# Row one-hots of the expert lists: from three engines to GpSimd and ScalarE

## The chip, the cores and the metric

The kernel runs on one core of one Trainium2 chip. The metric is device time in microseconds of one launch; lower is better. The engines are called as in the profile: PE (TensorE), DVE (VectorE), ACT (ScalarE), POOL (GpSimd) and SP (SyncE, which issues transfers).

## What is computed

One block of a graph network followed by a mixture-of-experts block, for 6250 nodes of 512 features. Cut to what matters:

```python
# graph part
agg   = segment_sum(xn[src], dst)            # 106250 edges
h     = xn @ W_self + b + (agg / deg) @ W_neigh
x     = x + prelu(layernorm(h)) + xn
# expert part, on t = layernorm(x)
top_vals, top_idx = top_k(t @ gate.T, 2)     # 16 experts
h     = silu(einsum('td,efd->tef', t, w1))   # averaged per expert over its own rows
y     = einsum('ef,edf->ed', mean_e(h), w2)
x     = x + sum_k softmax(top_vals)_k * y[top_idx_k]
```

Every node picks two experts; an expert's hidden layer is averaged over the nodes that picked it. The kernel therefore sorts the 2 x 6250 picks into lists, one stretch of 128-row blocks ("slots", 114 in all) for each expert, gathers the rows by these lists, and runs the first expert layer on them.

## The kernel before

The nodes are 49 tiles of 128 rows (the last has 106). Each engine has its own program, written out by hand; semaphores order them. In order of time:

- **First phase** (to 207 us): normalise, project, write a table to HBM.
- **Neighbour sums** (to about 1311 us): GpSimd gathers table rows by edges (L617), ACT makes one-hots, PE sums them (L960), and DVE finishes one tile after the other in `gnn` (normalise twice, activation, residual; L1339 to L1369). PE turns each finished tile and multiplies it with the gate (L976, L861), about three tiles behind.
- **Lists** (about 1285 to 1373 us): the stretch that the change touches.
- **Expert loop** (to about 1585 us): GpSimd gathers the rows of each slot (L633), PE turns and multiplies them (L1064, L1053, L1055), DVE and ACT reduce and activate.
- **Output**: expert outputs mixed and stored.

The lists are made in two batches, 32 tiles and 17 tiles (`BATCH`). For each batch DVE runs `route(n)`: two best experts of each row, and running counts over the tiles; PE adds the counts of the rows below (`place`); and DVE runs `rows_to(n)`: the position of each row in its expert's list, split into `lof` (position modulo 128) and `hif` (block). The last instruction of `rows_to(n)` (L1475) gives the signal `i_row`, so `i_row` is 1 after the first batch and 2 after the second.

For each tile t and pick k a **row one-hot** `hots_lo[:, k * 49 + t, :]` is wanted: a 128x128 tile in f16 that holds, at column `lof`, the row's number. There are 98 of them. DVE makes one with one instruction, ACT with two:

```python
dve.tensor_scalar(hots_lo[:, k * TILES + t, :], iota16, lof[:, k, t:t + 1], token[:, t:t + 1], ALU.is_equal, ALU.mult)   # L1481
act.activation(gap[:, n % 4, :], iota16, ACT.Abs, bias=lof_less[:, k, t:t + 1])                                         # L761
act.activation(hots_lo[:, k * TILES + t, :], gap[:, n % 4, :], ACT.Relu, bias=token[:, t:t+1], scale=token_less[:, t:t+1])   # L771
```

Before the change ACT makes those of tiles 0 to 23 (48), 16 of them before it copies the last turned tile (`take_turned`, L729); DVE makes those of tiles 24 to 31 (16) between the last tile of `gnn` and `route(1)`, and those of tiles 32 to 48 (34) behind L1501, before it waits for `e_base` (two small products of PE, L1022 and L1023) and reads them in L1504.

Then DVE makes the **block one-hots** `hots_hi` in seven wide compares (L1515), each followed by a signal `i_lo`; PE multiplies the two kinds for all 98 (L1033), seven groups of 14, after it has waited once for all of ACT's one-hots (`i_low`). Ten small steps on DVE (L1518 to L1523) and a turn on PE (L1037) give the index list `idx2` (L1528), for which GpSimd waits before its first L633.

GpSimd's program has nothing between its last L617 and its first L633. Later, after its last gather, it computes the mixing weights (L641, L644) while DVE adds hidden rows (L1545). In the first phase it computes small scale factors (L587 to L599).

Of the kernel before, what the change touches and what calls it, by code (L numbers as in the profile page):

```python
# [4 lines left out]
P = 128  # L5
# [3 lines left out]
TILES = -(-N // P)  # L9
# [35 lines left out]
EPS = 1e-5  # L45
CREDIT = UNROLL
SPLIT_AT = 20
LOW_ACT = 24
LOW_FIRST = 16
BATCH = ((0, 32), (32, 17))  # L50
LATE = STEPS - TILES
# [45 lines left out]
def build(nc, x, src, dst, w_self, b_self, w_neigh, gamma, beta, alpha, gate_t, w1_t, w2_t, out):  # L97
    f32, f16, bf16, i32 = mybir.dt.float32, mybir.dt.float16, mybir.dt.bfloat16, mybir.dt.int32
    ALU = mybir.AluOpType
# [5 lines left out]
    with ctx:  # L105
        def sem(name):
            return ctx.enter_context(nc.semaphore(name))
# [4 lines left out]
        def sb(name, shape, dt=f32):  # L112
            return ctx.enter_context(nc.sbuf_tensor(name, shape, dt))
# [32 lines left out]
        pick = sb("pick", [P, EXPERTS])  # L146
        token = sb("token", [P, BLOCKS * BLOCK])
        iota16 = sb("iota16", [P, P], f16)
        token_less = sb("token_less", [P, LOW_ACT])
        kbase = sb("kbase", [EXPERTS, EXPERTS])  # L150
        valid = sb("valid", [P, 1])
        nowhere = sb("nowhere", [P, 1])
# [89 lines left out]
        def wide_of(words):  # L242
# [9 lines left out]
        hots_hi, hots_lo = (spread_of[:, n * 2 * TILES * P:(n + 1) * 2 * TILES * P].rearrange("p (j n) -> p j n", j=2 * TILES)  # L252
                            for n in range(2))
# [6 lines left out]
        def cut_o(words):  # L260
            lists_at[0] += words
            assert lists_at[0] <= RING * D
            return old[:, 2 * (lists_at[0] - words):2 * lists_at[0]].bitcast(f32)

        def per_pick(words):
            return words.rearrange("p (k t) -> p k t", k=2)

        posf, hif, lof, lof_less, kb = (per_pick(cut_o(2 * TILES)) for _ in range(5))
# [56 lines left out]
        d_x1, d_x2, d_t2, d_xt = [sem(f"d_{n}") for n in ("x1", "x2", "t2", "xt")]  # L325
        d_lg, d_mask, d_pos, d_x2st, d_zero = [sem(f"d_{n}") for n in ("lg", "mask", "pos", "x2st", "zero")]
        i_row, i_lo, i_low, i_map, i_met, i_turn, i_idx = [sem(f"i_{n}") for n in ("row", "lo", "low", "map", "met", "turn", "idx")]
        i_free, i_gap = sem("i_free"), sem("i_gap")

        e_cnt, e_n, e_base, e_reach, e_list, e_done = [sem(f"e_{n}") for n in ("cnt", "n", "base", "reach", "list", "done")]  # L330

# [207 lines left out]
        def _(pool):  # L539
            ln = Count(pool, p_link, 0)  # L540
            loose = dict(allow_small_or_imprecise_dtypes=True)
# [8 lines left out]
                                       pattern=[[-1, P]], channel_multiplier=1))  # L550
            pool.iota(bounds[:, :], pattern=[[P, TILES - 1]], base=P, channel_multiplier=0, **loose)
            pool.iota(kvals[:, :], pattern=[[1, STEPS]], base=0, channel_multiplier=0, **loose).then_inc(s_const, 1)
            pool.iota(token_less[:, :].rearrange("p t -> p t"), pattern=[[-P, LOW_ACT]], base=-1, channel_multiplier=-1, **loose)
            pool.memset(onesh[:, :], 1.0)
            pool.memset(kilo[:, :], SCALE)
            pool.memset(zero[:, :], 0.0)
# [5 lines left out]
                      channel_multiplier=1, **loose)  # L562
# [5 lines left out]
                               pattern=[[1, EXPERTS + 1]], channel_multiplier=-1)  # L568
            pool.affine_select(out=before16[:, :], in_=ones16[:, :], compare_op=ALU.is_gt, fill=0.0, base=0,
                               pattern=[[1, P]], channel_multiplier=-1)  # L570
            pool.affine_select(out=shift[:, :], in_=ones[0:EXPERTS, 0:EXPERTS + 1], compare_op=ALU.is_equal, fill=0.0,
                               base=-1, pattern=[[1, EXPERTS + 1]], channel_multiplier=-1).then_inc(s_const, 1)
# [37 lines left out]
            for g in range(GROUPS):  # L610
# [4 lines left out]
                for w in range(GT):  # L615
                    t = GT * g + w
# [2 lines left out]
                        in_offset=bass.IndirectOffsetOnAxis(ap=idx_all[:, t:t + 1], axis=0)).then_inc(c_g[g % GRING], 16)  # L619


            pool.wait_ge(d_zero, 16)
            pool.wait_ge(d_t2, TILES)
            pool.wait_ge(d_x2st, 16 * (1 + TILES))
# [15 lines left out]
            for k, pickd in enumerate((first, second)):  # L640
                last = pool.tensor_tensor(mixw[:, k, :, :], pickd[:, :, :], wide(k), ALU.mult)  # L641
# [7 lines left out]
        def _(act):  # L649
# [74 lines left out]
            def take_turned(i):  # L724
                r = rows_of(i)
                act.wait_ge(d_t2, i + 1)
                if i >= 2:
                    act.wait_ge(d_lg, i - 1)
                act.copy(x2t[:, i % 2, :, :, 0:r], chunks16(bank16(4), r)).then_inc(d_xt, 1)  # L729
# [22 lines left out]
            steps(act, body)  # L752


            picks = [(t, k) for t in range(LOW_ACT) for k in range(2)]

            def gaps(n):
                t, k = picks[n]
                if n >= 4:
                    act.wait_ge(i_low, n - 3)  # L760
                act.activation(gap[:, n % 4, :], iota16[:, :], ACT.Abs, bias=lof_less[:, k, t:t + 1]).then_inc(i_gap, 1)  # L761

            def lows(first, last):
                gaps(first)
                gaps(first + 1)
                for n in range(first, last):
                    t, k = picks[n]
                    if n + 2 < last:
                        gaps(n + 2)
                    act.wait_ge(i_gap, n + 1)  # L770
                    act.activation(hots_lo[:, k * TILES + t, :], gap[:, n % 4, :], ACT.Relu, bias=token[:, t:t + 1],  # L771
                                   scale=token_less[:, t:t + 1]).then_inc(i_low, 1)
# [1 line left out]
            act.wait_ge(i_row, 1)  # L774
            lows(0, LOW_FIRST)
            take_turned(TILES - 1)
            lows(LOW_FIRST, len(picks))
            act.wait_ge(d_x2st, 16 * (1 + TILES))
            for i in range(TILES - SUMS, TILES):
                cleared = act.copy(slots[:, i, :], zero[:, :])  # L780
# [55 lines left out]
        def _(pe):  # L836
# [188 lines left out]
            pe.matmul(ps[:, 3, 128:128 + SLOTS], ones[0:EXPERTS + 1, :], reach[:, :], start=True, stop=True).then_inc(e_list, 1)  # L1025

            pe.matmul(ps[:, 4, :], zero16[:, 0:P], zero16[:, 0:D], start=True, stop=True, skip_group_check=True)
            pe.wait_ge(i_low, 2 * LOW_ACT)
            for turn_no, n in enumerate(reversed(range(MAPS))):
                pe.wait_ge(i_lo, turn_no + 1)  # L1030
                for j in range(n * MAPPED, (n + 1) * MAPPED):
                    block = j % TILES // BLOCK
                    last = pe.matmul(ps[0:SLOTS, 4, block * P:(block + 1) * P], hots_hi[:, j, 0:SLOTS], hots_lo[:, j, :],  # L1033
                                     start=False, stop=True, skip_group_check=True)
# [49 lines left out]
            for c in range(FF // P):  # L1084
                for e in range(EXPERTS):
                    last = pe.matmul(ps[:, 7, c * EXPERTS + e:c * EXPERTS + e + 1], sums[:, e, c * P:(c + 1) * P], ones[:, 0:1],
                                     start=True, stop=True)
            last.then_inc(g_sum, 1)
            pe.wait_ge(g_diag, 1)
            for e in range(EXPERTS):  # L1090
                if e % 4 == 0:
                    pe.wait_ge(g_w2[e // 4], 16 * 4)
                for c in range(FF // P):
                    last = pe.matmul(ps[0:EXPERTS, 0, :], diag[:, c, e, :], w2[:, e, c, :],
                                     start=e == 0 and c == 0, stop=e == EXPERTS - 1 and c == FF // P - 1)
# [31 lines left out]
        def _(dve):  # L1127
# [94 lines left out]
            def stats_of(i):  # L1222
                r = rows_of(i)
                dve.wait_ge(a_x[i % UNROLL], 16 * (i // UNROLL + 1))
                return dve.bn_stats(stats[0:r, i % HALF, :], xin[0:r, i % UNROLL, :])
# [68 lines left out]
            for i in part_tiles(0):  # L1294
                last = stats_of(i)
# [6 lines left out]
            for i in range(TILES):  # L1302
                turned_low(i)
                for j in (HALF + 2 * i, HALF + 2 * i + 1) if i < HALF // 2 else ():
                    last = stats_of(j)
# [4 lines left out]
                for j in (UNROLL + 2 * (i - HALF // 2), UNROLL + 2 * (i - HALF // 2) + 1) if HALF // 2 <= i < HALF else \  # L1310
                        (i + UNROLL,) if i >= HALF and i + UNROLL < TILES else ():
                    q = j // HALF
                    last = stats_of(j)
# [161 lines left out]
                dve.tensor_copy(hif[:, :, at], hii[:, :, at]).then_inc(i_row, 1)  # L1475
                dve.wait_ge(i_row, n + 1)

            def lows(tiles):
                for t in tiles:
                    for k in range(2):  # L1480
                        dve.tensor_scalar(hots_lo[:, k * TILES + t, :], iota16[:, :], lof[:, k, t:t + 1], token[:, t:t + 1],  # L1481
                                          ALU.is_equal, ALU.mult)

            ln = Count(dve, v_link, count)
            route(0)
            gnn(LAST - 1, HALF - 1)
# [1 line left out]
            dve.wait_ge(i_free, 1)  # L1488
            rows_to(0)
            gnn(LAST, 0, TAIL, tail=True)  # L1490
            lows(range(LOW_ACT, BATCH[0][1]))
            route(1)
            rows_to(1)

# [4 lines left out]
            ln.link(dve.tensor_reduce(es[0:EXPERTS, 1:2], steps49[:, :], X, ALU.add))  # L1499
            dve.tensor_scalar(kbase[:, :], before[0:EXPERTS, 0:EXPERTS], es[0:EXPERTS, 1:2], None, ALU.mult).then_inc(e_n, 1)  # L1500
            dve.tensor_tensor(top[:, 1, :], top[:, 1, :], top[:, 0, :], ALU.subtract).then_inc(g_ex, 1)  # L1501
            lows(range(BATCH[1][0], TILES))
            dve.wait_ge(e_base, 1)
            ln.link(dve.tensor_copy(kslot, ps[:, 3, 0:EXPERTS]))  # L1504
            dve.tensor_copy(es[0:E1, 2:3], ps[0:E1, 3, 64:65])
# [63 lines left out]
            for k, copies in ((0, (2, 4)), (1, (3, 5)), (6, (7,))):  # L1569
                ln.link(dve.tensor_copy(part(k), w))  # L1570
                for c in copies:
                    last = dve.tensor_copy(part(c), part(k))
# [7 lines left out]
            for c in range(FF // P):  # L1580
                last = dve.tensor_tensor(diag[:, c, :, :], same,
                                         ps[:, 7, c * EXPERTS:(c + 1) * EXPERTS].unsqueeze(2).to_broadcast([P, EXPERTS, EXPERTS]),
                                         ALU.mult)
# [58 lines left out]
```

## Time and profile before

| | |
|---|---|
| time, median of 3 runs | 1687.58 us (1685.5 to 1687.65) |
| profiled execution: its time | 1686.77 us |
| profiled execution: its span | 1685.0 us |
| busy share PE / DVE / ACT / POOL | 72% / 61% / 53% / 59% |
| chain that ended last | PE 39%, POOL 24%, issue 16%, DVE 9%, DMA 7% |

The span is the time from the first to the last instruction of one execution; the time is measured around it. Busy shares are averages over the whole span, and the stretch of the lists is some 5% of it.

### The profile page before, as it was taken

To read this page: it belongs to the slowest core of one execution; us is meant where nothing else is said; L and a number is where in the kernel's file an instruction comes from. 1 tells how busy PE (TensorE), PEld (TensorE's weight loads), DVE (VectorE), ACT (ScalarE), POOL (GpSimd) and SP (SyncE) were. 2 spreads that over 40 slices of the span, in tenths; PEclk is the share of its full clock that TensorE was granted. 3 is DMA by queue.
4 is the path that set the end of the run, shared out by engine and by line. 5 is a ranking of instruction groups with operands and counts; after the bars stand their busy time and mean duration, and the time that the engine had idled before them with its cause. 6 is when DMAs were issued, how large, how long until landed. Compare 5 with 4: busy or idle time off the path is not lost.

```text
span 1685.0 us, 37100 instructions
## 1 busy us (share of the span) xinstructions
PE 1217.9 (72%) x7688; PEld 644.5 (38%) x7696; DVE 1028.5 (61%) x2918; ACT 886.9 (53%) x1932; POOL 992.6 (59%) x1193
## 2 busy tenths in 40 slices
PE   4989899999665555665565546666677159999876
PEld 2545444444322222222222222234444146777612
DVE  6676235546666665657566655655658966666626
ACT  3455445555644444444444444446667838888402
POOL 2223277676777777777777777777776025555200
PEclk9999999999988888778878897799999669999885
DMA  5445277777888887888888888778877526666547
GB/s 194 141 139 166 108 219 252 243 250 225 265 265 268 264 245 237 280 260 296 261 281 279 285 279 275 240 237 249 246 233 219 216 80 201 199 200 205 192 167 275
DMA packets 141638, 384.99 MB, mean 228 GB/s; under 512 B 22911, under 2 KB 23041, under 8 KB 141509
## 3 DMA queue, kind: packets, MB, share of 16 engines
q0 software_dynamic: 75840, 248.18, 48.9%
q1 hardware_dynamic: 62392, 130.43, 21.8%
q10 hardware_dynamic: 3276, 4.97, 0.9%
q8 instruction: 43, 0.70, 0.2%
q14 instruction: 87, 0.70, 0.1%
HBM read 323.78 MB, written 59.72 MB: 228 GB/s over the span
## 4 chain that ended last, share of the span: by engine, by line
PE 39%; POOL 24%; issue 16%; DVE 9%; DMA 7%; POOLq 2%; SPq 2%; ACT 1%; DVEq 0%; ACTq 0%
POOL work L617 24%; PE ps L861 13%; PE ps L960 10%; PE ps L1053 6%; DMA work<-table,work 4%; PE ps L1064 3%; PE ps L1055 3%; POOLq L612 2%; PE ps L1113 1%; SPq L525 1%; DMA work<-in_w_t 1%; DMA work<-in_x 1%; PE ps L907 1%; DVE slots L1515 1%; PE ps L934 1%
## 5 line engine op out<-in xcount | busy, mean ns | idle before, releaser
L617 POOL DMA_INDIRECT work<-table,work x832 | 828.4, 996 | 295.6 <-issue 239.8
L960 PE MATMUL ps<-work 128*128 x2056 | 574.6, 431 | 345.0 <-DMA work<-table,work 329.5
L960 PEld LDWEIGHTS ps<-work 128*128 128x128 f16 x2056 | 216.4, 106 | 589.9 <-issue 445.3
L715 ACT ACTIVATE work<-work,ones 128x512 f16<-128x512 f16 x259 | 185.3, 715 | 325.7 <-PE ps L963 325.2
L709 ACT ACTIVATE work<-iota_row,work 128x128 f16<-128x128 f32 x1040 | 331.3, 390 | 31.6 <-ACT work L715 23.9
L861 PE MATMUL ps<-wparts,slots 128*128 128x512 f16 x1176 | 274.1, 383 | 12.2 <-DVE slots L1251 12.2
L1339 DVE TENSOR_SCALAR inv<-ps 128x1 f32 (+2 forms) x49 | 7.7, 158 | 336.6 <-PE ps L963 331.9
L633 POOL DMA_INDIRECT slots<-x_d,betab x114 | 107.8, 946 | 161.8 <-PE ps L1064 83.9
L861 PEld LDWEIGHTS ps<-wparts,slots 128*128 128x128 f16 x1176 | 115.8, 99 | 139.8 <-DVE slots L1251 14.7
L1053 PE MATMUL ps<-work,wparts 128*128 x456 | 156.1, 382 | 2.2 <-ACT wparts L801 2.0
L801 ACT COPY wparts<-ps 128x1024 f16<-128x1024 f16 x114 | 115.3, 1012 | 59.8 <-PE ps L1064 59.1
L1055 PE MATMUL ps<-work,wparts 128*128 x456 | 125.0, 274 | 0.0
L1553 DVE TENSOR_REDUCE work<-ps 128x256 f32<-128x512 f32 x114 | 78.7, 691 | 41.4 <-PE ps L1055 40.3
L963 PEld LDWEIGHTS ps<-onesh,work 128*128 128x128 f16 x1028 | 68.3, 102 | 76.5 <-issue 28.5
L729 ACT COPY wparts<-ps 128x1024 f16<-128x1024 f16 (+1 forms) x49 | 49.4, 1009 | 81.3 <-PE ps L976 80.2
L721 ACT ACTIVATE slots<-ps,wscale 128x512 f32<-128x512 f32 (+1 forms) x49 | 33.6, 686 | 103.0 <-PE ps L861 103.0
L1545 DVE TENSOR_TENSOR slots<-slots,work 128x256 f32 x114 | 52.8, 464 | 39.2 <-issue 24.5
L1064 PE MATMUL ps<-identh,slots 128*128 128x128 f16 x912 | 70.8, 221 | 5.1 <-DMA slots<-x_d,betab 5.1
L1064 PEld LDWEIGHTS ps<-identh,slots 128*128 128x128 f16 x912 | 61.4, 99 | 20.3 <-issue 5.3
L681 ACT ACTIVATE work<-ps 128x512 f16<-128x512 f32 (+1 forms) x49 | 29.2, 596 | 75.7 <-PE ps L861 75.7
L587 POOL TENSOR_SCALAR var<-mv 128x4 f32<-128x4 f32 x11 | 2.5, 228 | 108.3 <-DVE mv L1233 108.3
L963 PE MATMUL ps<-onesh,work 128*128 128x1 f16 x1028 | 64.1, 166 | 0.0
(283 smaller groups left out, 1577.5 us busy)
## 6 DMA issues: line engine op xcount, KB each, us to landing
work<-in_x SPq DMA_DIRECT2D x96, 256.0 KB, 2.8
work<-in_w_t SPq DMA_DIRECT2D x48, 512.0 KB, 7.6
work<-table,work POOLq DMA_INDIRECT x832
table<-work SPq DMA_DIRECT2D x48, 256.0 KB, 2.0
x_d<-work SPq DMA_DIRECT2D x48, 256.0 KB
x_d<-slots SPq DMA_DIRECT2D x48, 256.0 KB
out_x<-slots SPq DMA_DIRECT2D x48, 256.0 KB
slots<-x_d SPq DMA_DIRECT2D x41, 256.0 KB
```

Source lines behind the costliest of these rows:

```text
L617: pool.indirect_dma_start(out=gath[:, g % GRING, w, :], out_offset=None, in_=table[:, :], in_offset=bass.IndirectOffsetOnAxis(ap=idx_all[: ...
L633: pool.indirect_dma_start(out=xf[:, b, :], out_offset=None, in_=x2_d[:, :], in_offset=bass.IndirectOffsetOnAxis(ap=idx2[:, k:k + 1], axis= ...
L709: last = act.activation(away[:, par, w, :], iota_row[:, :], ACT.Abs, bias=negd[:, ds(GT * k + w, 1)])
L715: act.activation(hot[:, slot, :, :], away[:, slot % 2, :, :], ACT.Relu, bias=ones[:, 0:1], scale=-1.0).then_inc(c_hot, 1)
L801: act.copy(xft[:, b, :, :, :], chunks16(bank16(6 + n % 2), P)).then_inc(f_xt, 1)
L861: last = pe.matmul(to, left(a, c), right(w, c), start=start and c == 0 and a == 0 and w == 0, stop=c == n - 1 and a == 1)
L960: pe.matmul(ps[:, ds(bank, 1), :], hot[:, s, w, :], gath_row[:, ds(at + (2 * w + half) * D, D)].unsqueeze(1), start=False, stop=True, skip ...
L963: last = pe.matmul(ps[:, BANKS:2 * BANKS, 0:1][:, ds(bank, 1), 0], hot[:, s, w, :], onesh[:, :], start=False, stop=True, skip_group_check= ...
L1053: pe.matmul(ps[:, HBANK + b, :].rearrange("p (u a n) -> p u a n", u=1, a=2), xft[:, b, 0, c, :], both, start=c == 0, stop=c == CHUNKS - 1, ...
L1055: last = pe.matmul(ps[:, HBANK + b, FF:2 * FF].unsqueeze(1), xft[:, b, 1, c, :], high, start=False, stop=c == CHUNKS - 1, skip_group_check ...
L1064: last = pe.transpose(bank16(6 + n % 2)[:, j * P:(j + 1) * P], xf[:, b, j * P:(j + 1) * P], identh[:, :])
L1553: dve.tensor_reduce(hid[:, b, :], ps[:, HBANK + b, :].rearrange("p (a n) -> p n a", a=2), X, ALU.add).then_inc(f_pre, 1)
```

## The change

All 50 one-hots that DVE made go to GpSimd and ACT; `lows` disappears from DVE's program. ACT now makes tiles 0 to 17 behind the first `i_row` signal (36 one-hots, with `take_turned` behind the first 16 as before) and tiles 32 to 41 behind the second (20). GpSimd makes tiles 18 to 31 behind the first signal (28) and tiles 42 to 48 behind the second (14), with the instruction that DVE used, and signals `i_plow` after each of its two blocks. PE waits for `i_low` at 56 and `i_plow` at 2 before L1033.

```diff
-LOW_ACT = 24
+LOW_ACT = (range(0, 18), range(32, 42))
+LOW_POOL = (range(18, 32), range(42, 49))
...
-        token_less = sb("token_less", [P, LOW_ACT])
+        token_less = sb("token_less", [P, LOW_ACT[-1].stop])
...
 # gpsimd, between the gathers of the table and those of the slots
+            for n, tiles in enumerate(LOW_POOL):
+                pool.wait_ge(i_row, n + 1)
+                for t in tiles:
+                    for k in range(2):
+                        last = pool.tensor_scalar(hots_lo[:, k * TILES + t, :], iota16[:, :], lof[:, k, t:t + 1], token[:, t:t + 1],
+                                                  ALU.is_equal, ALU.mult)
+                last.then_inc(i_plow, 1)
...
 # scalar
-            picks = [(t, k) for t in range(LOW_ACT) for k in range(2)]
+            picks = [(t, k) for tiles in LOW_ACT for t in tiles for k in range(2)]
+            first_picks = 2 * len(LOW_ACT[0])
...
-            lows(LOW_FIRST, len(picks))
+            lows(LOW_FIRST, first_picks)
+            act.wait_ge(i_row, 2)
+            lows(first_picks, len(picks))
...
 # tensor
-            pe.wait_ge(i_low, 2 * LOW_ACT)
+            pe.wait_ge(i_low, 2 * sum(len(tiles) for tiles in LOW_ACT))
+            pe.wait_ge(i_plow, len(LOW_POOL))
...
 # vector
-            lows(range(LOW_ACT, BATCH[0][1]))
...
-            lows(range(BATCH[1][0], TILES))
```

The table `token_less`, made by GpSimd at the start, grows from 24 to 42 columns.

## Rows read from the trace of the kernel before

**Rows 1.** The chain that ended last, 1290 to 1400 us: start, duration, instruction.

```profile
1325.56 2.45 DVE slots L1481 x11
...
1342.95 7.58 DVE slots L1481 x34
...
1354.75 12.13 DVE slots L1515 x7
```

**Rows 2.** The timeline of DVE, 1285 to 1392 us: start, duration, instruction.

```profile
1311.18 0.18 DVE L1475 CAST wparts<-wparts 128x64 f32<-128x64 int32 x1
...
1311.86 0.16 DVE L1342 TENSOR_TENSOR inv<-inv,wscale 106x1 f32<-106x1 f32 x1
...
1329.05 0.43 DVE L1429 COPY mixw<-ps 128x272 f32<-128x272 f32 x1
...
1341.73 0.17 DVE L1475 CAST wparts<-wparts 128x34 f32<-128x34 int32 x1
...
1342.76 0.19 DVE L1501 TENSOR_TENSOR top<-top 128x49 f32<-128x49 f32 x1
...
1350.46 0.15 DVE L1504 CAST wparts<-ps 128x16 bf16<-128x16 f32 x1
```

**Rows 3.** The timeline of PE, 1295 to 1400 us.

```profile
1327.47 0.49 PE L861 MATMUL ps<-gwp,wparts 128*128 128x16 f16 x12 [0.96 <-ACT wparts L729]
...
1343.43 0.21 PE L1023 MATMUL ps<-es,before 16*17 16x1 f32 x2
...
1356.63 6.57 PE L1033 MATMUL ps<-slots 128*114 128x128 f16 x56 [0.51 <-DVE slots L1515]
...
1366.92 0.99 PE L1033 MATMUL ps<-slots 128*114 128x128 f16 x14 [0.74 <-DVE slots L1515]
```

**Rows 4.** The timeline of ACT, 1295 to 1400 us.

```profile
1327.31 0.98 ACT L761 ACTIVATE wparts<-iota,wparts 128x128 f16<-128x128 f16 x3
...
1347.82 1.25 ACT L771 ACTIVATE slots<-wparts,token,token_less 128x128 f16<-128x128 f16 x3
```

**Rows 5.** Windows: length; busy (count) of PE, PEld, DVE, ACT, POOL; PEclk; DMA; GB/s.

```profile
1357.00:1360.00 3.00, 3.00 (x28) 2.69 (x26) 3.00 (x3) 0.00 (x0) 0.00 (x0) 0.50 0.02 5
...
1362.00:1364.00 2.00, 1.73 (x23) 1.59 (x22) 2.00 (x2) 0.00 (x0) 0.00 (x0) 0.81 0.00 0
1364.00:1368.00 4.00, 2.43 (x37) 2.01 (x34) 2.92 (x3) 0.00 (x0) 0.00 (x0) 1.00 0.00 0
```

**Rows 6.** The timeline of POOL, its wait before the second set of gathers.

```profile
1372.87 0.94 POOL L633 DMA_INDIRECT slots<-x_d,betab  x1 [72.61 <-DVE betab L1528]
```

**Rows 7.** The timeline of POOL at the start: two conversions of a tile.

```profile
6.26 0.28 POOL L565 CAST identb<-ident 128x128 bf16<-128x128 f32 x1
6.50 0.28 POOL L566 CAST iota<-iota_row 128x128 f16<-128x128 f32 x1
```

**Rows 8.** The timeline of POOL, 1566 to 1578 us.

```profile
1569.87 1.53 POOL L641 TENSOR_TENSOR mixw<-first,top 128x784 f32<-128x784 bf16 x1
1571.34 1.52 POOL L641 TENSOR_TENSOR mixw<-second,top 128x784 f32<-128x784 bf16 x1
1572.94 1.92 POOL L644 TENSOR_TENSOR mixw<-mixw 128x784 f32<-128x784 f32 x1
```

**Rows 9.** The timeline of DVE, 1566 to 1578 us.

```profile
1569.48 3.68 DVE L1545 TENSOR_TENSOR slots<-slots,work 128x256 f32 x1 [0.25 <-issue]
...
1573.68 1.46 DVE L1545 TENSOR_TENSOR slots<-slots,work 128x256 f32 x1
1575.30 0.42 DVE L1545 TENSOR_TENSOR slots<-slots,work 128x256 f32 x1 [0.16 <-DVE slots L1545]
```

**Rows 10.** The timeline of DVE, 56 to 64 us.

```profile
58.27 0.43 DVE L1193 TENSOR_TENSOR slots<-slots 128x257 f32<-128x257 f32 x1
```

**Rows 11.** The timeline of POOL, 20 to 60 us: one line, two times.

```profile
43.38 0.22 POOL L599 TENSOR_SCALAR gb<-nmr 128x4 f32<-128x4 f32 x1
...
58.44 0.34 POOL L599 TENSOR_SCALAR gb<-nmr 128x4 f32<-128x4 f32 x1
```

More of the change, by code:

```diff
@@ L327, in build @@
         i_row, i_lo, i_low, i_map, i_met, i_turn, i_idx = [sem(f"i_{n}") for n in ("row", "lo", "low", "map", "met", "turn", "idx")]
-        i_free, i_gap = sem("i_free"), sem("i_gap")
+        i_free, i_gap, i_plow = sem("i_free"), sem("i_gap"), sem("i_plow")
         e_cnt, e_n, e_base, e_reach, e_list, e_done = [sem(f"e_{n}") for n in ("cnt", "n", "base", "reach", "list", "done")]
@@ L552, in _ @@
             pool.iota(kvals[:, :], pattern=[[1, STEPS]], base=0, channel_multiplier=0, **loose).then_inc(s_const, 1)
-            pool.iota(token_less[:, :].rearrange("p t -> p t"), pattern=[[-P, LOW_ACT]], base=-1, channel_multiplier=-1, **loose)
+            pool.iota(token_less[:, :].rearrange("p t -> p t"), pattern=[[-P, LOW_ACT[-1].stop]], base=-1, channel_multiplier=-1, **loose)
             pool.memset(onesh[:, :], 1.0)
@@ L1476, in rows_to @@
                 dve.wait_ge(i_row, n + 1)
[L1478 to L1482, printed above, removed]
             ln = Count(dve, v_link, count)
```

## The prediction, made before the change was run

> **What bounds the kernel now.** I read the chain that ended last first, in the stretch between the end of the neighbour sums and the start of the expert loop. There the chain is DVE's almost without a break, and three groups carry it: the row one-hots of lows() in two blocks of 16 and 34 instructions, and the seven wide compares of L1515 that make the block one-hots [rows 1]. PE's products L1033 run beside those compares and end 1.0 us behind the last one, at 1366.92 + 0.99 = 1367.91 [rows 3]. That is the point to follow: GpSimd waits 72.61 us for the list of indices that comes out of it [rows 6], and everything later starts from those gathers. So a microsecond at 1367.91 should be a microsecond of the kernel.
>
> Then I read the timelines engine by engine, to see what would end each wait once DVE's two blocks are gone.
>
> **What the change removes.** The first block ends when L1429 starts, at 1329.05 [rows 2]. L1429 also needs the logits of the last tile, which PE ends at 1327.47 + 0.49 = 1327.96 [rows 3]. With 0.1 us for the signal the second routing can start at 1328.05: 1.0 us gained, not the 3.6 us of the block. The second block ends before L1504, at 1350.46 [rows 2]. L1504 waits for e_base, which PE gives at 1343.43 + 0.21 = 1343.64 [rows 3]: it could run at 1343.75, 6.7 us earlier. DVE's chain is shorter by 1.0 + 6.7 = 7.7 us.
>
> **What it adds on ScalarE.** ACT made 32 one-hots between 1327.31 and 1347.82 + 1.25 = 1349.07 [rows 4]: 21.8 / 32 = 0.68 us each. It now makes 20 there (ending at 1327.3 + 13.6 = 1340.9), then waits for the second i_row signal, which DVE gives behind L1475 at 1341.73 + 0.17 = 1341.90 [rows 2], less the 1.0 us gained: 1340.9 too. Then come 20 more, 13.6 us and some 0.4 us of filling the pair of steps: 1355.0. PE's first L1033 started at 1356.63 [rows 3]; 7.7 us earlier it would be 1348.9, but it waits for all of i_low, so ACT now holds it until 1355.0. From there 98 products are left with nothing to hide them: 0.107 us each at the granted clock of 0.50 (3.00 / 28), 0.066 at 1.00 (2.43 / 37) [rows 5]. Before, the clock rose from 1.2 to 2.4 GHz between 1362 and 1364 (0.81 in that window), some 6.1 us behind the first product. If it does so again: 57 slow ones in 6.1 us, 41 quick ones in 2.7 us, 8.8 us, end at 1363.8, which is 4.1 us gained. All slow: 10.5 us, 1365.5, 2.4 us gained. So ScalarE alone eats half of the 7.7 us. Its 8 clears and the exponent behind lows() move by some 6 us; the expert loop needs them far later, so they cost nothing. The wider token_less table and the two semaphores are costed at nothing, being made in the first microseconds, where the wait for the inputs covers them.
>
> **What it adds on GpSimd.** 28 tensor_scalars behind the first signal, 14 behind the second. GpSimd is idle there and nothing is queued behind them but the gathers of [rows 6], which come far later; so their own time is covered up to about one microsecond each. No row shows such an instruction on POOL. From below: a conversion of one 128x128 tile came every 6.50 - 6.26 = 0.24 us [rows 7], call it 0.25. From above: L644, two f32 inputs of 784, 1.92 us; taking 0.2 us as fixed (the 128x4 row [rows 11] is 0.22) this is 2.2 ns a column, so 0.48 us for 128. L641 with one 16-bit input gives 1.7 ns a column, 0.42 us [rows 8]. I take 0.42, since two operations on a 16-bit tile with two scalars per partition resemble it more than a conversion. GpSimd would end its blocks at 1323.3 and 1346.9, before ACT.
>
> **What it does to VectorE meanwhile.** This decides. At 1569.48 DVE's addition L1545, 0.42 us when alone, took 3.68 us and ended at 1573.16 [rows 9]; POOL ran its two L641 from 1569.87 to 1572.86 [rows 8], end on end. The next L1545 started at 1573.68, took 1.46 us and ended at 1575.14; POOL's L644 ended at 1574.86. Both times DVE's instruction with two inputs in SBUF ended 0.3 us behind the last POOL instruction, and the first time it did not get in between the two. With one input the other way round: POOL's L599, 0.22 us elsewhere, took 0.34 us and ended at 58.78 [rows 11], just behind DVE's L1193 with two SBUF inputs (58.27 to 58.70) [rows 10]. So I expect that DVE's two-input instructions stand still while a block of GpSimd's runs.
>
> The Trainium skill (SBUF — State Buffer, section SBUF: two separate sides) says that VectorE and GpSimd share a pair of ports under an exclusive lock that is held for a whole instruction, and that a VectorE instruction with two SBUF inputs needs it against a GpSimd instruction that reads SBUF; the trace agrees with 3.68 us where 0.42 is usual. By that rule the change loses; without it, it gains the 4.1 us of above.
>
> The first signal falls at 1311.18 + 0.18 = 1311.36. The first two-input instruction of the last tile is L1342, at 1311.86 [rows 2]. If it waits for all 28, it is late by 28 x 0.42 - 0.3 = 11.5 us, and with it the rest of the tile, the routing and the second signal. Behind the second signal the first such instruction is L1501, 0.86 us later [rows 2]. If it waits for 14, L1504 comes 14 x 0.42 + 0.3 behind the signal, where it would have come 1.85 behind it (1343.75 - 1341.90): 4.3 us late. If an instruction ahead of it is held already, some 1.4 us more.
>
> **Sum.** -7.7 + 11.5 + 4.3 = +8.1 us. ACT then starts its last 20 at 1352.4 and ends at 1366.5, PE needs 8.8 more: 1375.3, behind DVE's chain (1367.91 + 8.1 = 1376.0), so ACT adds nothing. The profiled execution took 1686.77 us; the median of the runs is 0.81 above it, so I add to the median: 1687.58 + 8.1 = 1695.7, say 1696. With 0.25 us an instruction DVE's sum is -7.7 + 6.7 + 2.0 = +1.0, but ACT and PE then set the end (1340.9 + 6.7 + 14.1 + 8.8 = 1370.5): +2.6, 1690. With 0.48 it is -7.7 + 13.1 + 5.2 = +10.6, and 1.4 more where the second block is held from its start: 1699.6.
>
> **Rivals.** *Nothing is held*: GpSimd's instruction reads one small tile, and the stall seen was against POOL instructions of two inputs. Then ACT sets PE's start and 1687.58 - 4.1 = 1683.5, 1682 to 1685.3 by the bounds. It decides if L1342 and the instructions behind it keep their durations. For it: only one small POOL row (0.12 us late) shows a one-input POOL instruction in any conflict. Against it: that row.
> *They take turns*: the tile's 24 two-input instructions (L1148 to L1150 three times, twice, and L1342, L1356, L1357, L1359, L1362, L1369) each wait half a POOL instruction, 24 x 0.21 = 5.0 us, and 0.6 us behind the second signal. DVE's chain is then at -2.1, but ACT begins its last 20 at 1345.9 and ends at 1360.0, PE at 1368.8: +0.9, 1688.5, up to 1692 for longer waits. Against it: the first L1545 did not get between two POOL instructions.
> *GpSimd is much slower*: if each of the two operations costs a pass like L644, 0.96 us, and DVE is held: -7.7 + 26.6 + 11.9 = +30.8, 1718; taking turns, about 1705 to 1710. No row excludes it.
>
> **Chances.** Held throughout 0.45 (1690 to 1700); taking turns 0.17; nothing held 0.22; much slower 0.14; something else 0.02. 0.2% is 3.4 us, a little more than the 2.15 us between the runs shown, about what can be told from no change. Faster: over half of "nothing held", 0.14. Same: the rest of it, most of "taking turns" and the cheapest end of the first, 0.24. Slower: 0.62. The range 1683 to 1710 leaves out the lower third of "nothing held" (0.07) and most of "much slower" (0.12). The likeliest case's own range is 1690 to 1700.
>
> **What would show it.** Right: in the last tile L1342 takes some 11 us instead of 0.16, ending with POOL's 28th instruction; L1501 or one before it some 5 us; POOL's new line at a mean near 0.42; i_row's second signal near 1352; L1515 unchanged in length; L1033 ending near 1376. Wrong: two-input instructions at their old lengths under POOL's (then PE waits for ACT until 1355), POOL at 0.25 or at 1 us, or POOL stretched instead of DVE.

## The result, and the profile after

The changed kernel takes 1694.8 us (median of 6 runs, 1691.31 to 1696.09) against 1687.26 us for the kernel before (6 runs, 1684.44 to 1689.47): ratio 1.0044, 95% interval 1.0031 to 1.0057. It is 7.5 us slower, and 1696 was forecast. The way in which it loses the time is not the forecast one.

GpSimd's timeline first (start, duration, engine, line, operation, count, and the idle time ahead with what ended it), in the stretch of the lists:

```profile
1313.47 23.33 POOL L627 TENSOR_SCALAR slots<-iota,wparts,token 128x128 f16<-128x128 f16 x28 [11.23 <-DVE wparts L1487]
1344.73 23.53 POOL L627 TENSOR_SCALAR slots<-iota,wparts,token 128x128 f16<-128x128 f16 x14 [7.93 <-DVE wparts L1487]
```

14 one-hots take as long as 28. The same timeline asked for 1355 to 1360 us alone, and then all 42 by their line (shortest, median and longest in ns):

```profile
1350.66 12.96 POOL L627 TENSOR_SCALAR slots<-iota,wparts,token 128x128 f16<-128x128 f16 x1
```

```profile
L627 POOL TENSOR_SCALAR slots<-iota,wparts,token x42: 784/810/12964, 1313.5 to 1367.5; 128x128 f16<-128x128 f16 x42
```

One instruction of GpSimd's lasts 12.96 us, 16 times the median. DVE's timeline shows beside what:

```profile
1313.18 0.19 DVE L1487 CAST wparts<-wparts 128x64 f32<-128x64 int32 x1
...
1313.86 0.16 DVE L1354 TENSOR_TENSOR inv<-inv,wscale 106x1 f32<-106x1 f32 x1
...
1317.52 0.35 DVE L1160 TENSOR_TENSOR fix<-guess 128x1 f32<-128x1 f32 x1
...
1319.98 0.82 DVE L1369 SCALAR_TENSOR_TENSOR work<-work,guess,betab 106x512 f32<-106x512 f32 x1
...
1328.11 0.82 DVE L1381 TENSOR_TENSOR slots<-work,slots 106x512 f16<-106x512 f32 x1
1331.43 0.44 DVE L1441 COPY mixw<-ps 128x272 f32<-128x272 f32 x1 [2.50 <-PE ps L872]
...
1344.46 0.18 DVE L1487 CAST wparts<-wparts 128x34 f32<-128x34 int32 x1
...
1344.85 0.36 DVE L1503 TENSOR_SCALAR steps<-steps,es 16x49 f32<-16x49 f32 x1
...
1346.54 0.17 DVE L1508 CAST wparts<-ps 128x16 bf16<-128x16 f32 x1 [0.73 <-PE ps L1034]
...
1350.77 12.19 DVE L1519 TENSOR_TENSOR slots<-iota,wparts 128x1596 f16<-128x1596 f16 x7
1376.54 0.29 DVE L1522 COPY wparts<-ps 114x128 f32<-114x128 f32 x1 [13.58 <-PE ps L1045]
```

Four of the same instructions in DVE's timeline of the kernel before, where they are L1148, L1357, L1498 and L1515:

```profile
1315.49 0.16 DVE L1148 TENSOR_TENSOR fix<-guess 128x1 f32<-128x1 f32 x1
...
1317.44 0.75 DVE L1357 SCALAR_TENSOR_TENSOR work<-work,guess,betab 106x512 f32<-106x512 f32 x1
...
1342.12 0.24 DVE L1498 TENSOR_SCALAR steps<-steps,es 16x49 f32<-16x49 f32 x1
...
1354.68 12.19 DVE L1515 TENSOR_TENSOR slots<-iota,wparts 128x1596 f16<-128x1596 f16 x7
```

The long instruction runs from 1350.66 to 1363.62; DVE's seven wide compares (L1519, L1515 before) from 1350.77 to 1362.96. They are not longer than before: 12.19 us both times. L1354, which was forecast to take some 11 us, takes its usual 0.16 [rows 2]. Instructions behind it lose 0.2 us or less each, and not all do (L1160: 0.35 us, 0.16 before). By these rows DVE went on and GpSimd's instruction stood still; the experiments test it.

PE's and ACT's timelines, to hold against [rows 3, 4]:

```profile
1368.36 8.14 PE L1045 MATMUL ps<-slots 128*114 128x128 f16 x98 [16.16 <-POOL slots L627]
```

```profile
1357.07 1.25 ACT L780 ACTIVATE slots<-wparts,token,token_less 128x128 f16<-128x128 f16 x3
```

At 1352.20 PE has done what lies ahead of its 98 products, and waits 16.16 us for GpSimd. ACT's one-hots were done at 1358.32, 10 us before the products start. The chain that ended last says the same:

```profile
1344.73 1.70 POOL slots L627 x3
1346.43 0.73 issue
1347.16 21.11 POOL slots L627 x11
1368.36 8.15 PE ps L1045 x98
```

To compare kernels without what happens earlier in a run, I count from the end of the first i_row signal's instruction (1311.36 before, 1313.37 after) to the second, and from there to the end of PE's products (1367.91 before, 1376.50 after). Each column is rounded by itself:

| kernel | first to second signal | second signal to PE's end | sum | against before | ratio of times, interval |
|---|---|---|---|---|---|
| before | 30.5 | 26.0 | 56.5 | | |
| changed | 31.3 | 31.9 | 63.1 | +6.6 | 1.0044 (1.0031 to 1.0057) |
| e1, second block to DVE | 31.3 | 21.6 | 52.8 | -3.7 | 0.9979 (0.9965 to 0.9992) |
| e2, DVE waits for GpSimd | 31.3 | 25.0 | 56.2 | -0.3 | 1.0006 (0.9992 to 1.0021) |
| e3, block numbers in PSUM | 31.3 | 20.9 | 52.1 | -4.4 | 0.9978 (0.9963 to 0.9993) |
| e4, first block to DVE | 33.2 | 31.1 | 64.3 | +7.7 | 1.0055 (1.0037 to 1.0072) |
| e7, e3 in another order | 31.3 | 19.4 | 50.6 | -5.9 | 0.9961 (0.9946 to 0.9976) |
| e8, PSUM in the kernel before | 30.6 | 26.0 | 56.5 | 0.0 | 1.0002 (0.9989 to 1.0014) |
| e10, gaps between compares | 31.3 | 27.9 | 59.1 | +2.6 | 1.0020 (1.0003 to 1.0037) |

1 us is 0.059%: each kernel's stretch gives its ratio within the interval. So the stretch accounts for the times. e5, e6 and e9 were run once, to read their traces, and stand in no row. The signal came 2.0 us later in the changed kernel's profile than in the one before; over the profiles of all twelve kernels it lies anywhere between 1308.6 and 1316.4, so the 2.0 us are not put down to the change. One run each of e7, e8 and e10 was far longer (1865 us and more), and the ratios leave these out, so that they are not simply quotients of the medians given.

### The profile page after: what moved, and what is told of

It reads as the page before. It is cut to its first block, busy times and chain, and to the rows that moved or that the text cites. A ratio compares the mean times of both kernels' runs of the same rounds, so it can differ in the third digit from the quotient of the medians.

```text
span 1692.5 us, 37109 instructions
## 1 busy us (share of the span) xinstructions
PE 1215.0 (72%) x7688; PEld 644.1 (38%) x7696; DVE 1020.3 (60%) x2868; ACT 893.0 (53%) x1948; POOL 1039.8 (61%) x1235
## 4 chain that ended last, share of the span: by engine, by line
PE 41%; POOL 23%; issue 16%; DMA 8%; DVE 7%; POOLq 2%; SPq 2%; ACT 1%; DVEq 0%; ACTq 0%
POOL work L618 22%; PE ps L872 13%; PE ps L971 11%; PE ps L1065 6%; DMA work<-table,work 5%; PE ps L1076 3%; PE ps L1067 3%; POOLq L613 2%; POOL slots L627 1%; SPq L526 1%; PE ps L1125 1%; DMA work<-in_x 1%; DMA work<-in_w_t 1%; PE ps L918 1%; PE ps L945 1%
## 5 line engine op out<-in xcount | busy, mean ns | idle before, releaser
L641 POOL DMA_INDIRECT slots<-x_d,betab x114 | 107.6, 944 | 101.9 <-PE ps L1076 84.0
L1549 DVE TENSOR_TENSOR slots<-slots,work 128x256 f32 x114 | 52.9, 464 | 39.1 <-issue 24.4
## 6 DMA issues: line engine op xcount, KB each, us to landing
work<-in_w_t SPq DMA_DIRECT2D x48, 512.0 KB, 13.5
```

The lines of the kernel that those rows point to most:

```text
L641: pool.indirect_dma_start(out=xf[:, b, :], out_offset=None, in_=x2_d[:, :], in_offset=bass.IndirectOffsetOnAxis(ap=idx2[:, k:k + 1], axis= ...
```

## The experiments

**e1: GpSimd's second block back to DVE.** Is it the second block, or the first and ACT's longer list?

```diff
-LOW_POOL = (range(18, 32), range(42, 49))
+LOW_POOL = (range(18, 32),)
+LOW_DVE = range(42, 49)
...
 # vector, ahead of the wait for e_base
+            lows(LOW_DVE)
```

> GpSimd's second block (tiles 42 to 48, 14 one-hots) goes back to DVE, ahead of its wait for e_base; its first block stays. Theory A (GpSimd's second block is what ends last, since one of its instructions stands still under DVE's seven wide compares): DVE's compares start 14 x 0.22 - 0.73 = 2.4 us later than in the changed kernel, at 1353.2 in its terms, and end at 1365.4, PE 1.0 behind them at 1366.4 instead of 1376.5: 10.1 us less, about 1684.7 us, ratio to the kernel before 0.998. Rival B (the loss comes from the first block, which slows DVE's last tile, or from ACT's longer list): the time stays at 1692 to 1697.

Measured 1685.16 us, 0.9979. PE's timeline:

```profile
1358.08 7.82 PE L1046 MATMUL ps<-slots 128*114 128x128 f16 x98 [3.98 <-ACT slots L781]
```

PE now waits for ACT, and starts 10.0 us earlier, counted from the second signal (13.7 us behind it instead of 23.7). Theory A holds; what the first block costs is in the table, 0.7 us up to the second signal, and the kernel is still faster than the one before.

**e2: DVE waits for GpSimd before its compares.**

```diff
+            dve.wait_ge(i_plow, 2)
             for n in reversed(range(MAPS)):
```

> One wait is added to the changed kernel: DVE begins its seven wide compares only when GpSimd's second block is done. Theory A (the compares hold GpSimd's instruction up for as long as they run): GpSimd, no longer interrupted, ends at 1344.7 + 14 x 0.79 = 1355.8, DVE runs its compares from 1356 to 1368.1, PE ends at 1369.1 instead of 1376.5: 7.4 us less in spite of the added wait, about 1687.4, ratio 1.000. Rival C (GpSimd needs the 23.5 us by itself, whatever DVE does): DVE starts at 1368.4, the end is at 1381.6: 5 us more, about 1699.9, ratio 1.0075.

Measured 1688.81 us, 1.0006. GpSimd's timeline, its line, and DVE's timeline:

```profile
1345.96 11.57 POOL L627 TENSOR_SCALAR slots<-iota,wparts,token 128x128 f16<-128x128 f16 x14 [7.94 <-DVE wparts L1487]
```

```profile
L627 POOL TENSOR_SCALAR slots<-iota,wparts,token x42: 785/810/1320, 1314.7 to 1356.7; 128x128 f16<-128x128 f16 x42
```

```profile
1357.57 12.21 DVE L1520 TENSOR_TENSOR slots<-iota,wparts 128x1596 f16<-128x1596 f16 x7 [5.34 <-POOL slots L627]
```

DVE stands idle for 5.34 us more, and the kernel is 6 us faster than the changed one: GpSimd's block falls from 23.53 to 11.57 us, its longest instruction from 12.96 to 1.32. Theory A holds, rival C falls.

**e3: one operand of the compares in PSUM.**

```diff
-            ln.link(dve.tensor_tensor(hi16, hif, kb, ALU.add))
+            hi_ps = ps[:, 6, 0:2 * TILES]
+            ln.link(dve.tensor_tensor(hi_ps.rearrange("p (k t) -> p k t", k=2), hif, kb, ALU.add))
...
-            flat_hi = hi16.rearrange("p k t -> p (k t)")
+            flat_hi = hi_ps
```

> The changed kernel with one operand of DVE's wide compares (the block numbers, 98 a partition) kept in PSUM, in f32, so that these compares read one tensor from SBUF and one from PSUM; the same work otherwise. Theory A1 (what holds GpSimd up is the second SBUF input): the longest instruction of GpSimd's is no longer 12.96 but 0.8 us, GpSimd ends at 1355.8, ACT at 1358.2 lets PE go, PE ends at 1366.5: 10 us less, about 1684.8, ratio 0.998. Rival A2 (any long DVE instruction that reads SBUF holds it up): no change, about 1694.8, ratio 1.0044.

Measured 1684.7 us, 0.9978. DVE's and GpSimd's timelines:

```profile
1352.43 12.16 DVE L1520 TENSOR_TENSOR slots<-iota,ps 128x1596 f16<-128x1596 f16 x7
```

```profile
1346.23 11.58 POOL L627 TENSOR_SCALAR slots<-iota,wparts,token 128x128 f16<-128x128 f16 x14 [7.94 <-DVE wparts L1487]
```

Here `ps` is PSUM, where PE's products land; the other tiles are in SBUF. The compares are as long as ever and run beside GpSimd's block, which now takes 11.58 us. A1 holds: it is the second input from SBUF that shuts GpSimd out, not the length of DVE's work. The edit also turns that operand from f16 to f32, and this was not varied by itself. But f32 alone does not keep the two engines out of each other's way: L1369 of the changed kernel, whose tiles are f32 in SBUF, took 0.82 us beside GpSimd's block where it took 0.75 before.

**e8, the control of e3**: the same two lines changed in the kernel before.

> The kernel before with the block numbers in PSUM alone, nothing on GpSimd. Control of e3: its seven compares took 12.16 us against 12.19, so if the gain of e3 is GpSimd's freedom, this one runs as before, ratio 1.000, interval within 0.2%. Rival: the operand in PSUM is what is faster, ratio 0.998 or less.

Measured 1690.64 us against 1688.98, 1.0002 (0.9989 to 1.0014). The operand in PSUM is worth nothing by itself that these runs can tell.

**e4: GpSimd's first block back to DVE, the second stays.**

```diff
+LOW_POOL = ((2, range(42, 49)),)
+LOW_DVE = range(18, 32)
...
             gnn(LAST, 0, TAIL, tail=True)
+            lows(LOW_DVE)
             route(1)
```

> GpSimd's first block (tiles 18 to 31, 28 one-hots) goes back to DVE, between the last tile and the second routing; its second block stays. Theory A: DVE needs 28 x 0.223 = 6.2 us there, of which 2.5 were idle, and its last tile is 1.4 us quicker without GpSimd beside it, so the second signal comes 2.3 us later; GpSimd's second block takes 23.5 us from there as before: 2.3 us more than the changed kernel, about 1697.1, ratio 1.0058. Rival B (the first block is what costs): the last tile's 1.4 us and whatever else it holds come back, the time falls below 1690, ratio under 1.002.

Measured 1696.67 us, 1.0055. GpSimd's line:

```profile
L628 POOL TENSOR_SCALAR slots<-iota,wparts,token x14: 784/792/12966, 1348.6 to 1371.3; 128x128 f16<-128x128 f16 x14
```

The second signal comes 1.9 us later (33.2 against 31.3), and GpSimd's line again has one instruction of 12.966 us. Theory A holds and rival B falls. The stretch is 1.1 us longer than the changed kernel's, where 2.3 were expected.

**e5: the price of one instruction on GpSimd.**

```diff
 # first block
+    pool.tensor_scalar(hots_lo[...], iota16, lof[:, k, t:t + 1], None, ALU.is_equal)
 # second block
+    pool.tensor_scalar(hots_lo[...], iota_row, lof[:, k, t:t + 1], token[:, t:t + 1], ALU.is_equal, ALU.mult)
```

> As e3 (block numbers in PSUM), but GpSimd's first block runs the comparison alone (it leaves out the multiplication by the row number, so the lists are not the reference's), and its second block reads the column numbers in f32 instead of f16. What makes one instruction 0.79 us where 0.42 was taken? Theory P1 (each of the two operations costs a pass): the first block falls to about 0.45 us an instruction. Theory P2 (the two scalars read per partition, or a fixed cost): a little below 0.79, by one scalar. Theory P3 (the 16-bit input is converted first): the second block falls to about 0.6. If none holds, both stay at 0.79.

The two lines, first and second block:

```profile
L628 POOL TENSOR_SCALAR slots<-iota,wparts x28: 595/606/1132, 1308.7 to 1326.5; 128x128 f16<-128x128 f16 x28
```

```profile
L630 POOL TENSOR_SCALAR slots<-iota_row,wparts,token x14: 784/786/1130, 1339.2 to 1349.9; 128x128 f16<-128x128 f32 x14
```

The type of the input makes no difference (0.786 against 0.79): P3 falls. Without the second operation and its scalar it is 0.61, not 0.45: P1 falls as it was sized. The second operation and its scalar cost 0.18 us together; which of the two it is stays open, and so P2 is not shown. Its single time (1677.32 us) says nothing, since the lists are others.

**e6: two-input instructions on GpSimd.** The forecast rested on L641, an instruction with two inputs. Do these keep DVE out?

```diff
 # gpsimd, behind the first signal; DVE makes the first block's one-hots as in e4
+            for j in range(28):
+                pool.tensor_tensor(hots_hi[:, j, :], iota16, iota_row, ALU.mult)   # read by nobody
...
 # vector, ahead of the wide compares, which write hots_hi again
+            dve.wait_ge(i_plow, 1)
```

> As e4 (DVE makes the first block's one-hots), and behind the first signal GpSimd runs 28 multiplications of two 128x128 tiles in SBUF whose results nobody reads, beside DVE's last tile. Theory D (GpSimd's instructions with two inputs, end on end, keep DVE's two-input instructions out, as at L1545 in the kernel before): from the first signal to the end of the last tile's final instruction it is 14.2 us alone; here at least 24 us, one of DVE's instructions being 8 us or longer. Rival E (short instructions let DVE in between, whatever their inputs): at most 17 us, none above 1 us, and GpSimd's block is longer than 28 x 0.42 = 11.8 us.

GpSimd's line, and three of DVE's small two-input instructions beside it:

```profile
L626 POOL TENSOR_TENSOR slots<-iota,iota_row x28: 424/429/879, 1316.5 to 1328.9; 128x128 f16<-128x128 f16 x28
```

```profile
1321.59 0.35 DVE L1166 SCALAR_TENSOR_TENSOR fix<-fix,var 128x1 f32<-128x1 f32 x1
1321.97 0.35 DVE L1167 SCALAR_TENSOR_TENSOR guess<-fix,guess 128x1 f32<-128x1 f32 x1
1322.36 0.35 DVE L1165 TENSOR_TENSOR fix<-guess 128x1 f32<-128x1 f32 x1
```

They take 0.35 instead of 0.16 us, and in that stretch both engines start an instruction every 0.39 us: one of GpSimd's, one of DVE's, in turn. The last tile ends 1332.83 - 1316.38 = 16.5 us behind the signal, against 14.2 alone. Rival E holds, theory D falls.

**e9: the same with eight long ones.**

```diff
-            for j in range(28):
-                pool.tensor_tensor(hots_hi[:, j, :], iota16, iota_row, ALU.mult)
+            for j in range(8):
+                pool.tensor_tensor(hots_hi[:, 4 * j:4 * j + 4, :], gammab, betab, ALU.mult)
```

> As e6, but GpSimd's unread multiplications are 8 of 128x512 in f32 instead of 28 of 128x128: by L644's 2.2 ns a column and 0.2 us about 1.3 us each, 10.6 us in all. In e6 each of DVE's two-input instructions waited for at most one of GpSimd's; L1545 in the kernel before waited for two. Theory F (DVE waits for the instruction that is running, however long): DVE's two-input instructions that meet one take up to 1.5 us and none more, and GpSimd's block is drawn out beyond 10.6 us, to 11 to 14 us; the last tile ends about 17 to 20 us behind the first signal. Rival G (long ones leave no gap between them): one of DVE's instructions takes 3 us or more, up to the 9 to 10 us that is left of the block, and the last tile ends 23 us behind the signal or later.

```profile
L626 POOL TENSOR_TENSOR slots<-gammab,betab x8: 1261/1270/1272, 1315.7 to 1324.3; 128x512 f16<-128x512 f32 x8
```

```profile
1320.68 1.19 DVE L1166 SCALAR_TENSOR_TENSOR fix<-fix,var 128x1 f32<-128x1 f32 x1
1321.91 1.19 DVE L1167 SCALAR_TENSOR_TENSOR guess<-fix,guess 128x1 f32<-128x1 f32 x1
```

No instruction of DVE's waits for more than one of GpSimd's; the tile ends 1335.26 - 1315.62 = 19.6 us behind the signal. Theory F holds, except that GpSimd's block is not drawn out: 1315.70 to 1325.52 is 9.8 us.

**e10: a wait between the compares.**

```diff
                                   ... ALU.is_equal).then_inc(i_lo, 1)
+                dve.wait_ge(i_lo, MAPS - n)
```

> The changed kernel with a wait between DVE's seven wide compares: each begins when the signal of the one before has come, instead of end on end. Theory H (end on end they leave GpSimd no gap; with a gap it gets in one instruction each time): no GpSimd instruction is longer than 2.6 us, six get in between, DVE's compares take 12.2 + 6 x 0.8 = 17 us, and PE ends near 1369 instead of 1376.5 in the changed kernel's terms: 7.5 us less, about 1687, ratio 1.000. Rival I (a gap is not enough): one GpSimd instruction of about 13 us, ratio 1.0044 as in the changed kernel.

Measured 1691.43 us against 1688.25, 1.0020. GpSimd's line, and DVE's timeline:

```profile
L627 POOL TENSOR_SCALAR slots<-iota,wparts,token x42: 784/818/2579, 1312.3 to 1362.1; 128x128 f16<-128x128 f16 x42
```

```profile
1349.73 13.73 DVE L1519 TENSOR_TENSOR slots<-iota,wparts 128x1596 f16<-128x1596 f16 x7
```

H's mechanism holds, its sum doesn't. No instruction is near 13 us any more: GpSimd gets in one for each compare, so it is gaps that were missing. But I had each cost DVE 0.8 us. DVE's seven became only 13.73 - 12.19 = 1.5 us longer, 0.26 us for each of the six gaps, the added wait included; GpSimd, at one per 1.99 us, still ends last (20.6 us instead of 23.5), and half of the hoped gain comes.

**e7: the best version.** e3 leaves PE waiting for ACT. The groups are taken in an order that puts those of the first batch ahead.

```diff
+MAP_ORDER = (0, 1, 4, 5, 2, 3, 6)
...
-            pe.wait_ge(i_low, 2 * sum(len(tiles) for tiles in LOW_ACT))
-            pe.wait_ge(i_plow, len(LOW_POOL))
-            for turn_no, n in enumerate(reversed(range(MAPS))):
+            pe.wait_ge(i_low, 2 * len(LOW_ACT[0]))
+            pe.wait_ge(i_plow, 1)
+            for turn_no, n in enumerate(MAP_ORDER):
+                if turn_no == 3:
+                    pe.wait_ge(i_low, 2 * sum(len(tiles) for tiles in LOW_ACT))
+                    pe.wait_ge(i_plow, len(LOW_POOL))
```

> As e3, and DVE's compares and PE's products go in another order of groups: those whose row one-hots belong to the first batch come first, so that PE can start before ACT's and GpSimd's second blocks are done. Theory: PE ends 1.0 us behind DVE's last compare instead of 2.4 us (e3: 1366.99 against 1364.59): 1.4 us less than e3, about 1683.3 us, ratio 0.997. Rival: what ends last in e3 is not PE's start: ratio 0.998 as in e3.

Measured 1683.42 us, 0.9961. PE's timeline:

```profile
1353.73 4.87 PE L1049 MATMUL ps<-slots 128*114 128x128 f16 x42 [0.51 <-DVE slots L1524]
1359.38 0.99 PE L1049 MATMUL ps<-slots 128*114 128x128 f16 x14 [0.78 <-ACT slots L781]
...
1364.00 0.99 PE L1049 MATMUL ps<-slots 128*114 128x128 f16 x14 [0.74 <-DVE slots L1524]
```

PE follows DVE's compares again and waits 0.78 us for ACT. 0.9961 beats both kernels; against e3 the stretch is 1.5 us shorter, as expected, though the two intervals overlap.

## Why the prediction came out, point by point

The time was met; the step that carried it failed, and another of nearly the same size took its place, by luck. PE's end, forecast near 1376, came at 1376.50 (2.0 us of it from the later first signal), but the second signal, forecast near 1352, came at 1344.64.

- **What bounds the stretch: right.** A microsecond at the end of PE's products is one of the kernel, as the table shows over eight kernels.
- **What the change removes: right.** From the second signal to L1508 it is 1.90 us, before 8.56 to L1504: 6.7 us, as forecast. The second routing waits 2.50 us for the last tile's logits, so of the first block only the cover was gained, as forecast.
- **ScalarE: right.** From the second signal it needed 13.7 us, forecast 14.1; in e1 and e3 it is what PE waits for. The 98 products with nothing to hide them took 8.14 us, forecast 8.8.
- **The price of GpSimd's instruction: too small.** 0.79 us, not 0.42, and beyond the upper bound of 0.48. The price of L641 scaled down is right for what it is: e6 has 0.43 for a 128x128 instruction with two inputs. The one of the change, with two operations and a scalar for each, is another kind, and the nearest row was not near.
- **"DVE's two-input instructions stand still while a block of GpSimd's runs": wrong, the failed step.** From the first signal to the end of the last tile it took 15.6 us instead of 14.2: 1.4 us lost where 11.5 were forecast. On the way to the compares none of the 4.3 us forecast behind the second signal was lost. What held in its place: GpSimd's instruction stood still for the 12.2 us of DVE's compares. -5.9 us on DVE's way to the compares (+0.7 to the second signal, -6.7 behind it), then +12.5 us, which is PE's end 13.5 behind DVE's last compare instead of 1.0: +6.6 us. The forecast was -7.7 + 11.5 + 4.3 = +8.1.
- **The reading of [rows 8, 9].** I took from one place that the engine which runs end on end keeps the other out, and applied it to GpSimd alone. By e10 it is DVE's compares, issued without a wait between them, that leave no gap. In the last tile GpSimd and DVE take turns; most of DVE's instructions wait there for the one before, which fits e10, but was not varied there.
- **The rivals.** "They take turns" is what the last tile did, at 1.4 us instead of 5.0. "Much slower" was right about the price in part (0.79 of 0.96) and wrong about who is held. That PE would wait for GpSimd was in none of them: I had covered its second block with ACT's 14 us, which 14 x 0.79 = 11.1 us without the hold would have kept (e3: 11.6 us), and gave no price to what DVE's two-input instructions do to GpSimd. The last line names it, "POOL stretched instead of DVE", only as a sign of being wrong, though [rows 10, 11] showed just that direction: L599, 0.12 us late.
- **The port.** The Trainium skill (SBUF — State Buffer, section SBUF: two separate sides) calls the pair of ports an exclusive lock, not a share: whoever starts first has it, the other fully blocks. The trace agrees that one of the two stands still (12.96 us), and e3 agrees with the condition of two SBUF inputs. Which of the two started first can't be told here: the long record begins at 1350.66, the compares at 1350.77. With a hold for the whole instruction the trace does not agree where GpSimd is the holder: in e10 each of its instructions, 0.79 us long, cost DVE 0.26 us on average, and the measurement decides. The forecast named that rule, and applied it to the wrong loser.

What stays open: why L1545 waited for two of GpSimd's instructions [rows 8, 9]. It is no chance event: each of the twelve profiles shows it at that line, 3.67 or 3.68 us long. In the changed kernel (L1549 there):

```profile
1577.39 3.67 DVE L1549 TENSOR_TENSOR slots<-slots,work 128x256 f32 x1 [0.25 <-issue]
```

But e6 and e9, with two inputs on both sides, don't repeat it elsewhere. So that GpSimd's instructions never keep DVE out for longer than one of them is shown for the last tile, not in general.

## What to carry to other kernels

When work goes to GpSimd, list the DVE instructions with two SBUF inputs that run at the same time, and look for runs of them without a wait in between: GpSimd stops for the whole run, and whoever waits for GpSimd pays. Three cures were measured here on a kernel that was 0.4% slower: give that block to another engine (e1, 0.2% faster than before), let the run wait for it (e2, as before), or keep one operand of the run in PSUM (e3, 0.2% faster). And a time that comes out as forecast shows nothing of the reasons; only the rows of the steps do.

## What the runs showed of the hardware that was not expected

- A GpSimd instruction that is held up shows as busy: 12.96 us in one record, no idle time ahead of it. GpSimd's busy time is then not its work.
- The hold is uneven. GpSimd was out for 12.2 us; in e10 each of its instructions, 0.79 us long, cost DVE 0.26 us on average, the added wait included. It seems to need the port for a part of its time only; that was not measured by itself.
- Two tensors in SBUF may not be the only case. L1503, with one tensor and a scalar per partition, takes 0.36 us at the start of GpSimd's second block. It takes 0.36 or 0.37 in all nine kernels that have this block there, and 0.24 in the three that don't (before, e1, e8). What makes it slower was not tested.
- GpSimd's two-input instruction: 0.429 us for 128 columns, 1.270 for 512 (e6, e9), so by estimate 0.841 / 384 = 2.19 ns a column; by estimate only, since one of e6's inputs is f16 and both of e9's are f32. The Trainium skill (GPSIMD Engine Reference, section 3.1 Elementwise — side-by-side cycle accounting) gives some 2.6 cycles an element for such an instruction, at 1.2 GHz 2.17 ns by estimate: the trace agrees. With one tensor and scalars per partition, 128 columns took 0.61 us with one operation (e5), 0.79 with two.
